# A four-layer graph network on eight cores: inputs laid out group by group, turned rows loaded first, eight unread products at the front

**Profile.** One profiled execution on the slowest core, in us unless ns is written; L12 is line 12 of the kernel. 1 busy time (PEld: TensorE's weight loads), 2 busy tenths in 40 slices (PEclk: granted clock), 3 DMA queues, 4 the chain that ended last, 5 costly groups with the idle time before them and its releaser, 6 DMA issues.

```text
span 205.2 us, 4953 instructions; the slowest of 8 cores (204.0 to 205.2 us)
## 1 busy us (share of the span) xinstructions
PE 189.9 (93%) x1720; PEld 117.6 (57%) x1720; DVE 163.3 (80%) x376; ACT 154.2 (75%) x330; POOL 99.5 (48%) x126
## 2 busy tenths in 40 slices
PE   7799999999999999999999999999998799798861
PEld 2365667777777656565454455554544476676640
DVE  0278999989899898899889998999999955765131
ACT  2126578698968999789988979898868699955631
POOL 6000737662982679743424265136223742787631
PEclk9999999999999999999999999999999999999997
DMA  4499930100091224211572250425110500003110
GB/s 79 77 264 266 224 85 3 51 5 3 5 126 32 51 28 78 54 20 33 102 54 53 51 105 18 84 51 105 20 32 0 56 0 2 0 3 93 42 46 26
DMA packets 27975, 12.44 MB, mean 61 GB/s; under 512 B 21552, under 2 KB 26032, under 8 KB 27952
## 3 DMA queue, kind: packets, MB, share of 16 engines
q1 hardware_dynamic: 27952, 12.14, 29.8%
HBM read 5.85 MB, written 1.05 MB: 34 GB/s over the span
## 4 chain that ended last, share of the span: by engine, by line
PE 68%; DMA 7%; DVE 7%; ACT 7%; issue 6%; POOL 3%; POOLq 0%; SPq 0%; DVEq 0%; ACTq 0%
PE bank L1303 27%; PE bank L1239 9%; PE bank L1179 6%; PE bank L1223 6%; PE bank L1184 5%; DMA hn<-h 4%; PE bank L1272 4%; PE bank L1345 4%; PE bank L1391 3%; DMA xT<-in_x_T 2%; ACT squares L775 2%; ACT w_in L694 2%; POOL h L674 2%; PE bank L1197 2%; PE bank L1383 2%
## 5 line engine op out<-in xcount | busy, mean ns | idle before, releaser
L1303 PE MATMUL bank<-agg,w_in 128*128 128x512 f16 x180 | 45.2, 379 | 0.0
L674 POOL TENSOR_TENSOR h<-hT,h 128x512 f16<-128x512 f32 x20 | 23.1, 1160 | 44.6 <-ACT h L799 44.4
L1303 PE MATMUL bank<-h,w_hh 128*128 128x512 f16 x180 | 44.8, 379 | 0.0
L669 POOL TENSOR_TENSOR e<-e,adj_eps 128x512 f32<-128x512 f32 x16 | 20.4, 1297 | 27.1 <-ACT adj_eps L712 17.1
L1303 PEld LDWEIGHTS bank<-h,w_hh 128*128 128x128 f16 x180 | 16.8, 98 | 17.8 <-DVE hT L1100 0.5
L1303 PEld LDWEIGHTS bank<-agg,w_in 128*128 128x128 f16 x180 | 16.5, 98 | 17.8 <-issue 2.7
L970 DVE TENSOR_REDUCE maxima<-bank 128x4 f32<-128x512 f32 x32 | 20.6, 682 | 1.9 <-PE bank L1239 1.9
L1080 DVE SCALAR_TENSOR_TENSOR bank<-bank,unscale,hn 128x512 f32<-128x512 f32 x20 | 15.1, 757 | 3.0 <-PE bank L1303 2.6
L1223 PE MATMUL bank<-xT,w_qk 128*128 128x512 f32 x32 | 15.7, 608 | 1.0 <-DMA xT<-in_x_T 1.0
L830 ACT ACTIVATE hn<-bank,w_gru 128x512 f32<-128x512 f32 x20 | 13.6, 684 | 3.9 <-DVE bank L1080 3.8
L811 ACT ACTIVATE bank<-bank,b_half,half_unscale 128x512 f32<-128x512 f32 x20 | 14.9, 747 | 1.9 <-PE bank L1303 1.9
(11 more groups left out here) (130 smaller groups left out, 403.4 us busy)
## 6 DMA issues: line engine op xcount, KB each, us to landing
xT<-in_x_T SPq DMA_DIRECT2D x4, 256.0 KB, 5.3
x<-in_x SPq DMA_DIRECT2D x4, 256.0 KB, 6.7
adjT<-in_adj_T SPq DMA_DIRECT2D x4, 256.0 KB, 7.8
adj<-in_adj SPq DMA_DIRECT2D x4, 256.0 KB, 6.9
out<-x SPq DMA_DIRECT2D x3, 256.0 KB, 2.7
w_tail<-in_tail SPq DMA_DIRECT2D x1, 457.5 KB, 6.3
w_gru<-in_gru SPq DMA_DIRECT2D x1, 387.0 KB, 7.2
w_l<-in_L_weight_T SPq DMA_DIRECT2D x1, 320.0 KB, 4.8
```

The costliest lines, as they stand in the source:

```text
L669: pool.tensor_tensor(ev, ev, adj_eps[t % PAIR][:], ALU.mult).then_inc(prob_sb[1].sem, 1)
L674: pool.tensor_tensor(h16[t % LANES][:, 1, cols], hT[t][:, cols], h16[t % LANES][:, 0, cols], ALU.subtract).then_inc(hlo_sb[t], 1)
L1303: ins = pe.matmul(dst[:, 0:CW], w(a)[:, cols], state(b), start=(start and n == 0), stop=(stop and n == 2))
```

**Old kernel.**

| what | value |
|---|---|
| time, median of 3 runs | 206.74 us (206.38 to 206.95) |
| span of the profiled execution, slowest core (core 4) | 205.2 us |
| spans of the 8 cores | 204.0 to 205.2 us |
| TensorE busy | 189.9 us (93% of the span) |
| VectorE, ScalarE, GpSimd busy | 163.3, 154.2, 99.5 us |
| first turned rows, issue to landing, core 4 | 5.07 us |
| first projection, core 4 | starts at 6.94 us |

**Reference program.**

```python
# x, adj: (128, 128, 128) float32
x = layernorm(x + attention(x, adj, Wq, Wk, Wv, Wo, bo))      # 8 heads of 16; scores + log(adj + 1e-6)
x = layernorm(x + gated_graph(x, adj, nodemask, weight, w_ih, w_hh, b_ih, b_hh))   # 5 GRU steps
x = layernorm(x + normalised_conv(x, adj, W, b))
x = layernorm(x + gin(x, adj, eps, W1, b1, W2, b2))           # 128 -> 256 -> 128

# attention
q, k, v = (split_heads(x @ w.T) for w in (Wq, Wk, Wv))
scores = einsum("bhqd,bhkd->bhqk", q, k) / 4 + log(adj + 1e-6)[:, None]
out = merge_heads(softmax(scores) @ v) @ Wo.T + bo

# gated_graph, five times
m = h @ weight[l]
agg = einsum("bij,bid->bjd", adj != 0, m)
h = gru_cell(agg, h)
```

**Modification.** The host lays each of the four large inputs out as (group, node or feature, 512), so that a group is one stretch of 256 KB in memory. The tiles in the chip stay as they were, and so do the sizes of all loads. SyncE issues the first turned rows first, then the first half of the projection weights, then the second. The number of unread products at the very front goes from 12 to 8.

```diff
-WARM_UPS = (12, 2, 1, 2, 2, 2, 2, 4, 2, 2,)
+WARM_UPS = (8, 2, 1, 2, 2, 2, 2, 4, 2, 2,)
...
-        load_qk_weights:0.1 load_qk_weights:0 load_turned:0 load_attention_weights:0 load_turned:1 load_tail_weights:0
+        load_turned:0 load_qk_weights:0 load_qk_weights:0.1 load_attention_weights:0 load_turned:1 load_tail_weights:0
...
-    N, B, D = t_in["x"].shape
+    N, B, D = out.shape
...
-                sp.dma_start(by_graph(xT[t % PAIR][:]), xT_dram[:, graphs(t), :]).then_inc(xT_loaded[t].sem, 16)
+                sp.dma_start(by_graph(xT[t % PAIR][:]), by_graph(xT_dram[t])).then_inc(xT_loaded[t].sem, 16)
...
-                sp.dma_start(x[t][:], x_dram[:, graphs(t), :]).then_inc(x_loaded[t].sem, 16)
-                sp.dma_start(adjT[t][:], adjT_dram[:, graphs(t), :]).then_inc(x_loaded[t].sem, 16)
+                sp.dma_start(x[t][:], by_graph(x_dram[t])).then_inc(x_loaded[t].sem, 16)
+                sp.dma_start(adjT[t][:], by_graph(adjT_dram[t])).then_inc(x_loaded[t].sem, 16)
...
-                sp.dma_start(adj[t % PAIR][:], adj_dram[:, graphs(t), :]).then_inc(adj_loaded[t].sem, 16)
+                sp.dma_start(adj[t % PAIR][:], by_graph(adj_dram[t])).then_inc(adj_loaded[t].sem, 16)
...
+    def in_groups(v):
+        return v.reshape(P, -1, W).transpose(1, 0, 2)
...
-                part = lay[name][:, mine] if name in ("x", "adj", "x_T", "adj_T") else lay[name]
+                part = in_groups(lay[name][:, mine]) if name in ("x", "adj", "x_T", "adj_T") else lay[name]
```

More of the change, by code:

```diff
@@ L512, in _ @@
         def _(sp):
-            def graphs(t):
-                return slice(t * G, (t + 1) * G)
             def load_turned(t, _):
```

**After the run.** The edit saved 0.52% of the run time.

The changed kernel takes 206.3 us, median of 12 runs, beside 207.08 us for the kernel before in as many runs at the same place. The ratio is 0.9948, with a 95% interval from 0.9924 to 0.9971: faster by about 1.1 us (0.0052 x 207.08), and by 0.6 to 1.6 us with the interval.

The account below looks back on a forecast made before the run. TensorE was taken as the bound, its first projection awaiting turned rows or unread products. A 1.0 to 2.0 us gain less about 0.5 us for the low clock gave about 1.3 us: 205.5 us forecast, range 204.3 to 206.9 us.

Parts of the forecast that it names:

- two limits: Before the first projection: landing of the first turned rows and end of the unread products; moving both gains 1.0 to 2.0 us.
- How long the rows' transfer takes: First turned rows: with the transfer as long as before they land near 5.9 us; if shorter, 4.9 us becomes the limit.
- The price of the low clock: First projections on late cores: begun at half rate, they give back up to half the time to the rise, about 0.5 us.
- Its 1.3 us: The prediction's sum at the kernel's end: about 1.3 us earlier, from a 1.0 to 2.0 us gain less about 0.5 us.
- The way to the other side: Gap behind eight products keeps one core's clock low: 1.3 us gained, 3 us lost, 208.4 us; chance of slower overall 0.11.
- The carry to the end: Work after the first projection: later loads move forward with the first and are not awaited, so about 1.3 us remains.

**Why the prediction was right, and where a term of it was off.**

**The main cause.** The kernel became faster by 0.5% (ratio 0.9948, interval 0.9924 to 0.9971; 1.1 us) because both things that hold back TensorE's first projection became shorter together. The first turned rows land at 3.3 to 3.9 us instead of 4.9 to 6.8 us, and the unread products, matmuls on a constant tile that need no load, end at 4.9 to 5.1 us instead of 5.6 to 6.8 us. The first projection begins at 5.18 us on the slowest core instead of 6.94 us, and all work behind it follows. With eight products both load changes are needed: with the layout taken back the kernel took 1.0012 of the time before (0.9980 to 1.0044), with the load order taken back 1.0002 (0.9976 to 1.0028), with both taken back 1.0039 (0.9998 to 1.0079). With twelve products the layout alone gave 0.9969 (0.9935 to 1.0002) and both load changes 0.9966 (0.9940 to 0.9991), on two chips, so a gain from the order is not shown there. What the step from twelve products to eight is worth behind early loads is not settled by these ratios, since 0.9966 and 0.9948 overlap. That fewer are better there is shown by five products: 0.9916 (0.9888 to 0.9943), 1.0 us less than with twelve on the same chip, where the slowest core took 203.5 to 204.5 us with five and 204.5 to 205.7 us with twelve.

**Which limits stand at the start.** The prediction said that two limits stand close together, the landing of the rows and the end of the unread products, that the change moves both, and that the start would come between 4.9 and 5.9 us. That was right: on the slowest core it came at 5.18 us, right behind the eighth product (5.13 us), with the rows in place since 3.65 us. With five products it came at 4.0 to 4.4 us.

**How long the rows' transfer takes.** The prediction left open whether the layout shortens it. It is 2.8 us on the slowest core where it was 5.1 us. The layout alone did not do all of this, and the order alone none of it. In the old layout and order the rows took 3.2 to 5.1 us to land, issued first in the old layout 3.6 to 6.1 us, and in the new layout behind both halves of the weights 3.2 to 4.4 us; with both changes they took 2.5 to 3.0 us. The Trainium skill, DMA: Bandwidth & Descriptors, section Latency and other measured facts, reports lower rates for row pitches of large powers of two, measured from 512 KiB up, and advises contiguous tiles or a padded pitch. The pitch here was 8 KB, and no run shows whether the same thing is at work; why the old transfer moved only 38 GB/s between 3.0 and 4.5 us with the DMA engines 82% busy stays open.

**The price of the low clock.** The prediction took off about 0.5 us, half of the time from a late core's start to the rise of its clock. This is the term that was mis-sized. On the slowest core the first four matmuls took 3.04 us instead of 1.97 us, so 1.07 us was given back, because its clock rose only after 7 us; three other cores were about as late. Half of the time from 5.18 us to about 7.3 us is that 1.07 us, so the rule held and the moment put into it was wrong. The prediction had it from core 5 of the kernel before, where the rise was known only to come after 5.76 us. The row of its twelve unread products (start us, us) shows that it came later still:

```profile
1.52 5.30 PE L1203 MATMUL bank<-warm_tile 128*128 128x512 bf16 x12 [1.52 <-DVE warm_tile L874]
```

Twelve products in 5.30 us are 0.44 us each, half rate to the end at 6.82 us. The rest of the sum fitted. Its 1.3 us stands for a start about 1.8 us earlier less 0.5 us, without a reason for 1.8 out of the 1.0 to 2.0 us that it allowed, and the start came 1.76 us earlier. With 1.07 us in the place of 0.5 us the sum is about 0.7 us, and 0.70 us was left at the first scores. That the time fell by 1.1 us, near the 1.24 us forecast, is thus in part luck. The interval of 0.6 to 1.6 us holds 0.7 us as well, and the profiled executions, one of each kernel, show no more than 0.9 us between the slowest cores (205.2 and 204.3 us). What the rest of the 1.1 us is made of stays open.

**The way to the other side.** It was that idleness behind the eight products keeps the clock low, with 3 us lost. In the profiled execution of the changed kernel this did not happen, as the projection followed the eighth product within 0.07 us on all cores, and in the ten executions behind the ratio no core took over 204.9 us. The mechanism is real nonetheless, and the idle stretch is its likely cause: with eight products alone on the kernel before, the engine idled for 1.84 us on the core with the latest rows, the six first matmuls took 5.46 us instead of 2.81 us, and the first scores came at 12.34 us instead of 9.92 us, 2.4 us late. Over all executions of that kernel the slowest core took 206.9 us on average, against 205.7 us for the kernel before on the same chip. With the new layout but the old load order, three of eight cores were late in the same way behind idle stretches of 0.6 to 1.1 us (first scores at 10.9 to 11.0 us), and with twelve products on the same loads, on another chip, no core was late. What the change did right was to shorten the unread work only together with the loads.

**The carry to the end.** The prediction took it that nothing later gives the gain back. That was right: the distance between the two kernels is 0.70 us at 9 us and 0.77 us at 199 us on the slowest core.

**What to carry to other kernels.**

Unread products at the front have two duties that are easy to mix up: they must not outlast the first loads, and they must not end long before them, because cores that stood idle ahead of the clock's first rise reached the first scores up to 2.4 us late here, and the slowest core is the time. First bring the first loads forward (what the first product needs goes first, in one contiguous piece), look at the landing on all cores, and only then cut the unread work to that landing; here five products were safe, too (0.9916). When a change has several parts, test each alone, and look at the slowest core and at the mean of the cores: here one part by itself made the slowest core 1.2 us slower and its place was beside the other two.

**What the hardware showed that was not expected.**

- **The moment of the rise varies widely between cores doing the same.** All cores begin the unread products at 1.52 us. In the kernel before, the distance of the weight loads halves (0.43 to 0.21 us among the unread products, 0.86 to 0.43 us in the float32 projections) between about 4.3 us (core 0) and 7 us (core 5); in the changed kernel this happens between about 4.7 us (core 1) and 7.5 us (core 0). The Trainium skill, TensorE: Matmul & The Clock Gate, section What's actually happening, says that "the default state is throttled, and activity releases the throttle", that what measures the activity runs freely and does not restart with the kernel, and gives a scatter of about 500 ns either way. The trace agrees with the first, as every core begins at half rate; the second fits cores that start alike and rise at different times, but no run shows it by itself. The scatter between the cores measured here is about 1.4 us either way, and the measurement decides.
- **The granted clock of the profile does not show this.** In the stretches from 3.0 to 6.0 us it reads 1.00 in both kernels, while products of 512 columns start 0.43 us apart, which is 1.2 GHz. The rate at the front has to be read from the distance of the instructions. The Trainium skill, TensorE: Matmul & The Clock Gate, section Wait — 56ns, not 53.3ns?, gives 426.7 ns and 215.7 ns for such a product at the two levels; the trace agrees, with 0.43 us and 0.21 us.
- **Behind 0.6 us of idleness one core stayed at half rate** nearly until its first scores at 10.85 us. This was with the new layout, the old load order and eight products. Other cores of the same execution with up to 1.4 us of idleness were not touched: their clock had already risen, or it rose during the idle stretch. Where no idle stretch or one of at most 0.5 us came first, no core's clock rose later than about 7.7 us. The likely reading is that it matters where the idle stretch falls, and so the cost shows on some cores only.
- **The same load lands at very different times on the eight cores.** In the kernel before, four cores had the first rows at 4.9 to 5.1 us and four at 6.4 to 6.8 us, though all issued them at 1.73 us. With the new layout alone the spread was 5.0 to 6.2 us, and with the new order as well 3.3 to 3.9 us.
